# Three layer normalisations of a macaron block moved from VectorE to ScalarE

### What is the reference?

```python
x = x + 0.5 * ffn(layernorm(x))
x = x + attn(layernorm(x))      # (1 + s + s*s/2) for each score s, causal, 16 heads
x = x + 0.5 * ffn(layernorm(x))

def layernorm(x, eps=1e-05):
    m = jnp.mean(x, axis=-1, keepdims=True)
    v = jnp.var(x, axis=-1, keepdims=True)
    return (x - m) / jnp.sqrt(v + eps)
```

### What does the change do?

On the third attention sequence and on the first two of `ff2`, VectorE computes `shift` where it did `norm`, and ScalarE does `norm` at new places of its program. The waits of TensorE, and the counts of `shift`, `xn` and `xn_act`, follow; one wait for a square is dropped, because the new wait stands behind that square in ScalarE's order.

```diff
@@ VectorE
             dve.wait_ge(att.rstd, 3)
-            a.norm(2)
+            a.shift(2)
...
             dve.wait_ge(ff2.rstd, 1)
-            f2.norm(0)
+            f2.shift(0)
...
             dve.wait_ge(ff2.rstd, 2)
-            f2.norm(1)
+            f2.shift(1)
@@ ScalarE
             a.square(0, 1, 1)
+            act.wait_ge(att.shift, 2)
+            a.norm(2)
             a.square(0, 1, 0)
             act.wait_ge(att.xT_ps, 3)
             a.xT_hi(2)
...
             a.square(3, 1, 1)
             act.wait_ge(att.v_ps, 4)
             a.v_hi(3)
+            act.wait_ge(ff2.shift, 1)
+            f2.norm(0)
             a.square(3, 1, 0)
             a.v_full(3)
             act.wait_ge(ff2.xT_ps, 1)
             f2.xT_hi(0)
+            act.wait_ge(ff2.shift, 2)
+            f2.norm(1)
             act.wait_ge(att.s_ps, 12)
             a.square(3, 0, 1)
             a.square(3, 0, 0)
...
-            act.wait_ge(ff2.shift, 1)
+            act.wait_ge(ff2.shift, 3)
             f2.norm(2)
@@ TensorE
-            pe.wait_ge(att.xn, 2)
+            pe.wait_ge(att.xn_act, 2)
             a.xT(2)
-            pe.wait_ge(att.squares, 3)
             a.scores(0, 0)
...
-            pe.wait_ge(att.xn, 3)
+            pe.wait_ge(att.xn, 2)
             a.xT(3)
...
-            pe.wait_ge(ff2.xn, 1)
+            pe.wait_ge(ff2.xn_act, 1)
             f2.xT(0)
...
-            pe.wait_ge(ff2.xn, 2)
+            pe.wait_ge(ff2.xn_act, 2)
             f2.xT(1)
...
-            pe.wait_ge(ff2.xn_act, 1)
+            pe.wait_ge(ff2.xn_act, 3)
             f2.xT(2)
...
-            pe.wait_ge(ff2.xn, 3)
+            pe.wait_ge(ff2.xn, 1)
             f2.xT(3)
```

### What did one profiled run look like?

How to read it: one execution, slowest core, us unless ns; L and a number is a source line. 1 busy time by engine, 2 the same in 40 slices (tenths; PEclk the granted TensorE clock), 3 DMA queues, 4 the chain that set the end, 5 groups by cost and what they waited for, 6 DMA issues and landing times.

```text
span 89.0 us, 2613 instructions; the slowest of 8 cores (88.5 to 89.0 us)
## 1 busy us (share of the span) xinstructions
PE 77.7 (87%) x1053; PEld 56.4 (63%) x1053; DVE 72.2 (81%) x257; ACT 61.5 (69%) x120; POOL 34.1 (38%) x62
## 2 busy tenths in 40 slices
PE   4967989999998683999999999989999999999920
PEld 1335766987985342665585667465669899889610
DVE  4468997999999978998991779869778999879960
ACT  6376689666765979888989999895452864257410
POOL 4540416003332256859585493958500311000030
PEclk9999999999999999999999999999999999999985
DMA  1899200000000000000000000000000000000032
GB/s 31 157 224 305 79 4 7 0 0 0 0 11 0 0 0 0 0 11 0 0 7 0 0 0 7 0 7 4 0 0 7 0 0 0 0 7 0 0 135 101
DMA packets 1964, 2.46 MB, mean 28 GB/s; under 512 B 224, under 2 KB 1600, under 8 KB 1952
## 3 DMA queue, kind: packets, MB, share of 16 engines
q1 hardware_dynamic: 1952, 2.29, 9.4%
HBM read 1.77 MB, written 0.52 MB: 26 GB/s over the span
## 4 chain that ended last, share of the span: by engine, by line
PE 50%; DVE 33%; DMA 6%; SPq 3%; POOL 2%; issue 2%
PE ps L531 30%; PE ps L299 16%; DMA x_sb<-inputs 6%; DVE hl L249 5%; DVE xn_sb L100 5%; DVE ff_zg L238 2%; DVE ff_zs_sb L239 2%; DVE ff_zs_sb L242 2%; DVE ql L441 2%; PE ps L303 1%; PE ps L322 1%; POOL ff_rs L119 1%; DVE ff_ze L230 1%; DVE ff_lg L218 1%; PE ps L535 1%
## 5 line engine op out<-in xcount | busy, mean ns | idle before, releaser
L499 ACT ACTIVATE G<-ps 128x1024 f32<-128x1024 f32 x16 | 15.9, 1033 | 1.9 <-PE ps L531 1.9
L119 POOL TENSOR_TENSOR ff_rs<-ff_ve,neg_half 128x2 f32<-128x2 f32 x8 | 6.1, 760 | 18.6 <-DVE ff_ve L92 18.6
L521 POOL TENSOR_SCALAR_AFFINE_SELECT G<-G 128x512 f32<-128x512 f32 x16 | 9.9, 634 | 4.7 <-ACT G L499 4.7
L290 POOL TENSOR_TENSOR x_sb<-x_sb,y_sb 128x256 f32<-128x256 f32 x5 | 3.6, 724 | 21.1 <-ACT y_sb L278 21.1
L275 ACT ACTIVATE hh<-ps 128x512 f16<-128x512 f32 x16 | 9.3, 599 | 2.3 <-PE ps L299 2.0
L249 DVE SCALAR_TENSOR_TENSOR hl<-ps,hh 128x512 f16<-128x512 f32 x16 | 10.6, 684 | 0.2
L299 PE MATMUL ps<-w2h,hh 128*128 128x155 f16 x64 | 10.1, 231 | 0.0
L531 PE MATMUL ps<-G,vf 128*32 128x256 f32 x128 | 10.1, 385 | 0.0
L299 PE MATMUL ps<-w2l,hh 128*128 128x155 f16 x64 | 10.1, 231 | 0.0
L521 POOL TENSOR_SCALAR_AFFINE_SELECT G_last<-G_last 128x1024 f32<-128x1024 f32 x8 | 8.7, 1092 | 1.2 <-ACT G_last L499 1.1
L499 ACT ACTIVATE G_last<-ps 128x1024 f32<-128x1024 f32 x8 | 7.8, 1036 | 1.0 <-PE ps L531 0.9
(11 more groups left out here) (135 smaller groups left out, 218.3 us busy)
## 6 DMA issues: line engine op xcount, KB each, us to landing
x_sb<-inputs SPq DMA_DIRECT2D x4, 128.0 KB, 3.6
out_x<-x_sb SPq DMA_DIRECT2D x4, 128.0 KB, 1.9
aw_in<-inputs SPq DMA_DIRECT2D x1, 384.0 KB, 5.2
second_in<-inputs SPq DMA_DIRECT2D x1, 320.0 KB, 5.4
stack_in<-inputs SPq DMA_DIRECT2D x1, 192.0 KB, 4.6
first_in<-inputs SPq DMA_DIRECT2D x1, 144.0 KB, 3.2
first_in<-inputs SPq DMA_DIRECT2D x1, 128.0 KB, 4.4
stack_in<-inputs SPq DMA_DIRECT2D x1, 48.0 KB, 4.8
```

What stands on the lines that cost most here:

```text
L119: e.tensor_tensor(self.rs[:, s, :], self.ve[:, s, :], self.m.neg_half[:, :], ALU.pow).then_inc(self.rstd, 1)
L290: e.tensor_tensor(xs, xs, self.y_sb[:, s, :], ALU.add).then_inc(self.done_pool, 1)
L499: e.activation(self.squared(b, part, pair), self.score_pair(b, part, pair), ACT.Square, bias=1.0, scale=0.25 / (WS * WS)).then_inc(self.sq ...
L521: e.affine_select(out=g, in_=g, compare_op=ALU.is_ge, fill=0.0, base=0, pattern=[[0, blocks], [1, P]], channel_multiplier=-1).then_inc(sel ...
```

### How fast was the old version?

| | |
|---|---|
| time, median of 3 | 90.98 us (90.67 to 91.05) |
| profiled execution, its own time | 90.67 us |
| its span on the slowest core | 89.0 us (cores: 88.5 to 89.0) |
| PE busy | 77.7 us, 87% |
| DVE (VectorE) busy | 72.2 us, 81% |
| ACT (ScalarE) busy | 61.5 us, 69% |
| POOL (GpSimd) busy | 34.1 us, 38% |
| chain that ended last | PE 50%, DVE 33%, DMA 6% |
| of that chain, DVE at line 100 (`norm`) | 5% |
| granted TensorE clock | 0.98 to 1.0 of full speed |

### What did the forecast say?

TensorE and its in-order queue were taken to set the pace. Delays of 0.45 + 1.45 + 0.3 = 2.2 us, less about 0.3 us from a freer VectorE, gave 1.9 us on 90.98: 92.9 us, range 91.8 to 93.7.

### Did it help?

New time over old: 1.038, so slower.

| | before | after |
|---|---|---|
| time, median of 4 | 91.02 us | 94.69 us (94.27 to 94.88) |
| ratio | 1 | 1.038 (95% interval 1.034 to 1.042) |
| span of the slowest core | 89.0 us | 93.0 us (cores: 91.5 to 93.0) |
| DVE busy | 72.2 us | 70.1 us |
| ACT busy | 61.5 us | 64.0 us |

VectorE has less to do, ScalarE more, and the kernel is 3.8% slower. The ratio leaves out executions in which one die of the chip was slower than the other, here two of the four after. Lines of the page of the kernel after: busy time, TensorE and its granted clock over the span in 40 slices, and the chain that ended last.

The account below looks back on a forecast made before the run.

Parts of the forecast that it names:

- What bounds the kernel: Where the change acts: TensorE's in-order queue sets the pace; when each normalisation ends counts, not which engine has more idle time.
- First normalisation behind a square, 0.45 us later: Third attention sequence: on ScalarE the normalisation comes behind one square and ends near 35.65 us; TensorE starts 0.45 us later.
- Little slack in TensorE's order to take those 0.45 us back: After the third attention sequence, up to 56 us: little slack in TensorE's order to recover the 0.45 us.
- Second layer, first sequence, 1.45 us later: Behind a square and the copy of the values on ScalarE, the normalisation ends near 59.5 us, 1.45 us later than before.
- Second sequence, and ScalarE held up behind it, 0.3 us: Second layer: ScalarE waits for this normalisation; two squares and a copy come about 1 us later still, 0.3 counted at TensorE.
- 0.3 us back from a freer VectorE: Products that a freer VectorE delivers sooner take about 0.3 us off the sum of delays.
- The strongest way to no slowdown: Freed VectorE pulls remainders and gate chain forward, closing TensorE's small waits before 56 us: about 90.9 us; within 0.5%: chance 0.05.

### Why the prediction had the direction right and the size wrong

It forecast 92.9 us, 91.8 to 93.7; 94.69 us was measured. Main cause of the outcome: three normalisations that TensorE waits for in its order ended later, because on ScalarE they stood behind or ahead of squares, which is 2.6 us on the slowest core; and the longer idle of TensorE let its clock fall to 1.2 GHz from about 36.2 to 39.6 us, 1.35 us more on that core. With the whole change and TensorE kept busy by useless matmuls in two of the waits, the ratio was 1.028 instead of 1.038.

- **What bounds the kernel: right.** The prediction said that TensorE's in-order queue sets the pace and that only the end of each normalisation counts. VectorE lost 2.1 us of busy time and nothing was gained from it.
- **First normalisation behind a square, 0.45 us later: right** (transposes at 35.25 before and 35.70 after; the wait itself grew by 0.42 us, the rest is within the scatter of the cores' starts, so the exact agreement is luck).
- **Little slack in TensorE's order to take those 0.45 us back: right, but the step stopped there, and that is where it failed.** The sum took TensorE's work behind the wait to run at its old speed. It did not: transposes to transposes, 35.70 to 46.03 us, took 1.35 us longer for the same matmuls, with the clock at 0.50 from about 36.2 to 39.6 us. With this move alone the kernel took 92.4 us (1.015), and cores with the fallen clock took 10.39 us for that stretch against 9.05 us on cores without. In the trace of the kernel before, the wait was 1.34 us and the clock stayed at full speed; nothing in it said how close that was. This term was missing from the sum, not mis-sized; with the 2.6 us of lateness alone the kernel would have come to 93.6 us (90.98 + 2.6), within the forecast range.
- **Second layer, first sequence, 1.45 us later: right** (1.45 in the traces). That move alone, with the wait filled, cost 1.3 us (1.014).
- **Second sequence, and ScalarE held up behind it, 0.3 us: too small, 0.19 + 0.53 = 0.7 us.** The prediction had seen that ScalarE would wait here with two squares and the copy of the transposed sequence behind it, but counted too little of that. The small bias operation that stays on VectorE was taken at 0.15 us and took 0.57 us, so TensorE waited 0.52 us for the transposes where it waited 0.27 before. ScalarE stood idle 2.24 us ahead of the normalisation; the two squares, whose scores were ready at 64.27 us, began at 65.73, and the copy followed at 67.54 us, 1.2 us behind the end of the transposes (0.1 us before the change). TensorE reached the matmuls on that copy 0.18 us later by this, and those on VectorE's remainder another 0.34 us later, where it had waited for neither:

```profile
67.97 0.19 PE L299 MATMUL ps<-arh,xh 128*128 128x27 f16 x1 [0.18 <-ACT xh L265]
...
68.43 0.21 PE L299 MATMUL ps<-arh,xl 128*128 128x27 f16 x2 [0.20 <-DVE xl L209]
```

This is read from the timelines; no run took these waits away one by one.
- **0.3 us back from a freer VectorE: wrong, under 0.1 us.** With the second layer's first normalisation alone moved, 1.45 us of lateness shrank to 1.38. The whole change without the clock's part costs 2.5 us by the times and 2.6 by the traces.
- **The strongest way to no slowdown** (VectorE's products pull everything forward, 90.9 us) did not happen: in the kernel after, VectorE stands idle for TensorE, 2.64 us at one place of the second layer.

In numbers: 0.45 + 1.45 + 0.7 = 2.6 us where the prediction had 2.2 - 0.3 = 1.9, and the clock with about 1 us in the median time that it had not at all. How often a wait of a given length makes the clock fall stays open: by one profiled execution each, none of eight cores at 1.34 us (the kernel before), one at 1.59 us (a copy put ahead of VectorE's own normalisation), three and five at 1.76 us (the attention move alone and the whole change), all at the attention place; and at the second layer's place two and one of eight at 1.72 us (the second layer's two moves alone and the whole change). TensorE had been busy in all of 52 to 57.5 us ahead of the latter, against 2.5 of the 3 us from 31 to 34 ahead of the former; whether that matters is not shown.

### What carries over to other kernels?

Ask of a moved operation when it ends in its new engine's order and who waits for it, not how busy the two engines are on average. A wait of TensorE that grows is paid twice where its clock falls behind it: look at what it does in the microseconds ahead of the wait, and count the fall as a branch with its own price, since on eight cores the slowest one sets the time. An instruction that makes its engine wait for a late input also delays all that stands behind it there: put it behind work that is ready.

### What was not expected of the hardware?

The fall of the granted clock behind an idle of 1.6 to 1.8 us, with cores of one execution differing, was the surprise. At the attention place it cost 1.30 to 1.37 us on each of the nine cores where it was seen, by the time from the transposes of the third to those of the fourth sequence, and nothing on their neighbours. At the second layer's place it cost 0.7 to 0.8 us on each of three cores; why less there was not looked into.

Some of VectorE's operations on SBUF, the on-chip memory, ended only when a running GpSimd operation had ended. In the kernel before, the second tile of the third attention sequence's normalisation took 1.18 us, to 35.19 us, where the same operation took 0.34 at its quickest; GpSimd's mask ran to 35.12. With a copy put ahead of it, the first tile ran into the mask and took 1.23 us, to 0.07 us behind the mask's end again, and the second tile 0.33. In the kernel after, the bias operation on 128x2 elements took 0.73 us at 58.40 and ended with GpSimd's mask; its median is 0.16 us. VectorE and GpSimd of the kernel after:

```profile
58.40 0.73 DVE L95 SCALAR_TENSOR_TENSOR ff_nmr<-ff_mv,ff_rs 128x2 f32<-128x2 f32 x1
...
64.34 0.57 DVE L95 SCALAR_TENSOR_TENSOR ff_nmr<-ff_mv,ff_rs 128x2 f32<-128x2 f32 x1
...
58.03 1.09 POOL L521 TENSOR_SCALAR_AFFINE_SELECT G_last<-G_last 128x1024 f32<-128x1024 f32 x1
...
64.26 1.22 POOL L521 TENSOR_SCALAR_AFFINE_SELECT G<-G 128x512 f32<-128x512 f32 x2
```

The mask ends at 58.03 + 1.09 = 59.12 and the operation at 59.13; the first of the pair from 64.26 ends near 64.88 and the other operation at 64.91. The Trainium skill, in "SBUF — State Buffer", section "Who interferes with whom", says that a VectorE instruction with two SBUF inputs contends with a GpSimd instruction that reads SBUF; the bias operation (`ff_mv`, `ff_rs`) is of the first kind and the mask of the second, and the end times agree. No run took the mask away, so this is a reading of two traces. By this reading, moving a normalisation to ScalarE does not take VectorE's part of it out of GpSimd's way.
